# Attention: the values' high and low halves side by side, two matmuls per head for the weighted sum in place of three, half batches in two banks

**Trace summary.** One profiled execution on the slowest core, in us unless ns is written; L12 is line 12 of the kernel. 1 busy time (PEld: TensorE's weight loads), 2 busy tenths in 40 slices (PEclk: granted clock), 3 DMA queues, 4 the chain that ended last, 5 costly groups with the idle time before them and its releaser, 6 DMA issues.

```text
span 770.1 us, 19083 instructions
## 1 busy us (share of the span) xinstructions
PE 681.0 (88%) x5965; PEld 461.4 (60%) x5966; DVE 497.8 (65%) x1052; ACT 439.1 (57%) x837; POOL 350.9 (46%) x402
## 2 busy tenths in 40 slices
PE   3579999999999499989999999999998899648886
PEld 2447767766766355554666666655656799535553
DVE  6868878888886787542233332333777888867775
ACT  3468877887878454424555555554343433148884
POOL 3055655665666106720334444314660475325552
PEclk9879999999999679998999999999999999859998
DMA  6633434344330004431355554536652360000011
GB/s 192 212 100 96 136 106 118 113 115 125 105 102 30 22 11 137 158 79 35 115 170 155 172 164 151 175 119 212 203 194 89 109 227 1 0 1 8 29 34 42
DMA packets 76115, 83.98 MB, mean 109 GB/s; under 512 B 28578, under 2 KB 61218, under 8 KB 76068
## 3 DMA queue, kind: packets, MB, share of 16 engines
q1 hardware_dynamic: 72996, 74.98, 31.8%
q0 software_dynamic: 3072, 8.39, 3.2%
HBM read 43.90 MB, written 29.10 MB: 95 GB/s over the span
## 4 chain that ended last, share of the span: by engine, by line
PE 57%; DVE 21%; issue 9%; ACT 7%; POOL 2%; DMA 2%; DVEq 1%; ACTq 1%; POOLq 0%; PEldq 0%; PEld 0%; SPq 0%
PE ps L1648 5%; PE ps L1650 5%; PE ps L1649 5%; PE ps L1698 5%; PE ps L1767 5%; PE ps L1700 4%; PE ps L1699 4%; DVE smax L1165 3%; PE ps L1768 2%; PE ps L1710 2%; PE ps L1575 2%; PE ps L1590 2%; PE ps L1577 2%; PE ps L1591 2%; PE ps L1555 2%
## 5 line engine op out<-in xcount | busy, mean ns | idle before, releaser
L732 POOL TENSOR_TENSOR plo<-probs,phi 128x512 f16<-128x512 f32 x96 | 115.9, 1217 | 87.0 <-ACT probs L898 86.3
L1297 DVE SCALAR_TENSOR_TENSOR act<-ps,sil 128x512 f32<-128x512 f32 x71 | 48.9, 689 | 121.2 <-ACT sil L934 121.1
L895 ACT ACTIVATE phi<-ps 128x512 f16<-128x512 f32 x128 | 77.4, 605 | 37.0 <-PE ps L1591 33.7
L934 ACT ACTIVATE sil<-ps 128x512 f32<-128x512 f32 x71 | 42.3, 595 | 95.1 <-PE ps L1700 57.5
L774 POOL TENSOR_TENSOR kvs<-wstage 128x512 f32<-128x512 f32 x32 | 42.1, 1317 | 114.4 <-DMA wstage<-in_keys 79.5
L1165 DVE TENSOR_REDUCE smax<-ps 128x4 f32<-128x512 f32 x128 | 85.7, 681 | 9.1 <-PE ps L1577 8.9
L940 ACT ACTIVATE ahi<-act 128x512 f16<-128x512 f32 x71 | 44.7, 630 | 60.9 <-DVE act L1297 60.9
L898 ACT ACTIVATE probs<-ps 128x512 f32<-128x512 f32 x128 | 77.1, 603 | 2.0 <-POOL plo L732 1.9
L1301 DVE TENSOR_TENSOR alo<-act,ahi 128x512 f16<-128x512 f32 x71 | 49.4, 696 | 43.0 <-ACT ahi L940 43.0
L1698 PE MATMUL ps<-whi,xsT 128*128 x156 | 60.4, 387 | 4.1 <-issue 4.0
L1575 PE MATMUL ps<-mqk,c 128*128 128x512 f16 x128 | 50.6, 395 | 15.2 <-issue 8.1
(11 more groups left out here) (252 smaller groups left out, 2015.7 us busy)
## 6 DMA issues: line engine op xcount, KB each, us to landing
wstage<-in_experts SPq DMA_DIRECT2D x32, 384.0 KB, 3.3
kv_rows<-kvs SPq DMA_DIRECT2D x32, 384.0 KB, 2.5
kv<-kv_rows SPq DMA_DIRECT2D x16, 768.0 KB, 4.4
y_rows<-ys SPq DMA_DIRECT2D x39, 128.0 KB, 1.7
x_rows<-zeros SPq DMA_DIRECT2D x7, 640.0 KB, 4.8
wstage<-in_experts SPq DMA_DIRECT2D x16, 192.0 KB, 2.4
ctxT<-in_ctxT SPq DMA_DIRECT2D x8, 256.0 KB, 3.0
qst<-qhi SPq DMA_DIRECT2D x16, 128.0 KB
```

The lines of the kernel that those rows point to most:

```text
L732: pool.tensor_tensor(plo[:, tr % 4, :], probs[:, tr % 2, :], phi[:, tr % 4, :], ALU.subtract).then_inc(plo_ready[0], 1)
L895: a.activation(phi[:, tr % 4, :], ps[:, 2 + tr % 2, :], ACT.Exp, scale=SCALE)
```

**Starting point.**

| what | before |
|---|---|
| median of three runs | 773.29 us |
| the profiled execution: its time, its span | 771.99 us, 770.1 us |
| TensorE matmul busy, all stages | 681.0 us, 88% |
| VectorE busy | 497.8 us, 65% |
| ScalarE busy | 439.1 us, 57% |
| GpSimd busy | 350.9 us, 46% |
| TensorE, VectorE busy between 80 and 100 us (attention) | 19.41 us, 16.74 us |

**Reference program.**

```python
k = k.reshape(b, LKV, G, HD).transpose(0, 2, 1, 3)
v = v.reshape(b, LKV, G, HD).transpose(0, 2, 1, 3)
scores = jnp.einsum('bgrqd,bgkd->bgrqk', q, k) / jnp.sqrt(jnp.float32(HD))
...
w = jax.nn.softmax(scores, axis=-1)
out = jnp.einsum('bgrqk,bgkd->bgrqd', w, v)
out = out.reshape(b, H, LQ, HD).transpose(0, 2, 1, 3).reshape(b, LQ, HID)
return out @ Wo.T + bo
```

**Patch.** The high parts of a head's values, the column of ones and the low parts now lie side by side, 17 columns. The high weights are multiplied by all 17 at once, the low weights by the first nine. A head thus has two matmuls in place of three, and its low sums lie in eight columns of their own, which VectorE has to add. As 32 heads of 17 columns don't fit a bank, the first 16 heads of every batch go to bank 4 and the last 16 to bank 5. VectorE takes a half batch at steps 1, 5, 9 and 13, with a copy, a reciprocal, an addition and a product. TensorE waits, ahead of each half, for VectorE to have read the same half of the batch before. The memsets of two tensors become one.

```diff
--- before.py
+++ after.py
@@ -48,6 +48,7 @@
 KVBUF = 8
 YSB = 3
 HH = HD // 2
+VW = 2 * HD + 1
 PAIRED = HD * HH + HH * HH
 CHUNKS = LH * KC
 KV_LAG = 3
@@ -240,8 +241,9 @@
         bias2n = over("bias2n", [2, BW], F16)
         bias = over("bias", [P, BW], F16)
         kz = [over(f"kz{i}", [P, G, 2 * S], F16) for i in range(2)]
-        vhi = [over(f"vhi{i}", [P, 2, G, HD + 1], F16) for i in range(2)]
-        vlo = [over(f"vlo{i}", [P, 2, G, HD + 1], F16) for i in range(2)]
+        vals = [over(f"vals{i}", [P, 2, G, VW], F16) for i in range(2)]
+        vhi, vlo = ([vals[i][:, :, :, o:o + HD + 1 - h] for i in range(2)] for h, o in enumerate((0, HD + 1)))
+        osum = over("osum", [P, NH // 2, HD], F32)
         ctxT = [over(f"ctxT{i}", [P, KC, 2 * S], F32) for i in range(2)]
         xn = over("xn", [P, 2, D], F32)
         xhi = over("xhi", [P, KC, 2 * S], F16)
@@ -389,7 +391,8 @@
         xn_ready, small_full, small_free, hi_ready = sem("xn_ready"), sem("small_full"), sem("small_free"), sem("hi_ready")
         mqk_ready, mkq_ready = sem("mqk_ready"), sem("mkq_ready")
         max_row = [sem(f"max_row{i}") for i in range(2)]
-        s_done, max_done, st_done, exp_done, pv_done, att_done = (sem(n) for n in ("s_done", "max_done", "st_done", "exp_done", "pv_done", "att_done"))
+        s_done, max_done, st_done, exp_done, pv_done, att_done, sums_taken, sums_added = (
+            sem(n) for n in ("s_done", "max_done", "st_done", "exp_done", "pv_done", "att_done", "sums_taken", "sums_added"))
         plo_ready = [sem("plo_ready_pool"), sem("plo_ready_dve")]
         whi_done, wlo_done = sem("whi_done"), sem("wlo_done")
         rows_ready, hi_kept, rows_kept, xt_full, logits_full = (sem(n) for n in ("rows_ready", "hi_kept", "rows_kept", "xt_full", "logits_full"))
@@ -710,8 +713,7 @@
             pool.memset(zeros[:], 0.0).then_inc(filled, 1)
             pool.memset(bias[:], 0.0).then_inc(filled, 1)
             for i in range(2):
-                pool.memset(vhi[i][:], 1.0).then_inc(filled, 1)
-                pool.memset(vlo[i][:], 0.0).then_inc(filled, 1)
+                pool.memset(vals[i][:], 1.0).then_inc(filled, 2)
                 pool.memset(kz[i][:].bitcast(F32), 0.0).then_inc(filled, 1)
                 pool.memset(qst[i][:].bitcast(F32), 0.0).then_inc(filled, 1)
             pool.wait_ge(act_setup, 3)
@@ -1173,18 +1175,25 @@
                         weight_scales()
                     if jr == 0 and s == 14:
                         ternary()
-                    if s in (5, 13):
-                        rel = -2 if s == 5 else -1
+                    if s in (1, 5, 9, 13):
+                        rel, half = divmod((1, 5, 9, 13).index(s), 2)
+                        rel -= 2
                         br = 2 * jr + rel
                         if 0 <= br < B:
-                            u = br % 2
-                            v.wait_ge(pv_done, (2 * j + rel + 1) * G)
-                            O = ps[:, 4 + u, 0:NH * (HD + 1)].rearrange("p (h d) -> p h d", h=NH)
-                            ch.link(v.reciprocal(rden[:].unsqueeze(2), O[:, :, HD:HD + 1]))
-                            v.tensor_tensor(att[u][:].rearrange("p (h d) -> p h d", h=NH), O[:, :, 0:HD],
-                                            rden[:].unsqueeze(2).to_broadcast([P, NH, HD]), ALU.mult).then_inc(att_done, 1)
-
-            pair_loop(v, pair, ch, 4)
+                            u, hs = br % 2, slice(half * NH // 2, (half + 1) * NH // 2)
+                            b = 2 * j + rel
+                            alone(v, pv_done, b * G + (half + 1) * (G // 2))
+                            O = ps[:, 4 + half, 0:NH // 2 * VW].rearrange("p (h d) -> p h d", h=NH // 2)
+                            v.tensor_copy(osum[:], O[:, :, HD + 1:VW]).then_inc(sums_added, 1)
+                            ch.step(v.reciprocal(rden[:, hs].unsqueeze(2), O[:, :, HD:HD + 1]))
+                            alone(v, sums_added, b * 4 + (half * 2 + 1))
+                            v.tensor_tensor(osum[:], O[:, :, 0:HD], osum[:], ALU.add).then_inc(sums_added, 1)
+                            alone(v, sums_added, b * 4 + (half * 2 + 2))
+                            ch.wait()
+                            v.tensor_tensor(att[u][:].rearrange("p (h d) -> p h d", h=NH)[:, hs, :], osum[:],
+                                            rden[:, hs].unsqueeze(2).to_broadcast([P, NH // 2, HD]), ALU.mult).then_inc(att_done, 1)
+
+            pair_loop(v, pair, ch, 6)
             meet(v, attention_done)
 
 
@@ -1543,7 +1552,7 @@
                             bank_free(idx, i)
                             pe.transpose(M[0:NH, 0:S], smax[u][:], ident).then_inc(small_full, 1)
                         elif what == "turn":
-                            pe.wait_ge(att_done, 2 * j + rel + 1)
+                            pe.wait_ge(att_done, 4 * j + 2 * (rel + 1))
                             bank_free(idx, i)
                             for c in range(KC):
                                 mm = pe.transpose(M[:, c * S:(c + 1) * S], att[rel % 2][:, c * P:(c + 1) * P], ident)
@@ -1593,14 +1602,16 @@
                     ve, vr = n - LAG_V, nr - LAG_V
                     if 0 <= vr < B * G:
                         u, g, par = vr // G % 2, vr % G, vr // 16 % 2
+                        if g % (G // 2) == 0 and vr >= G:
+                            half = g // (G // 2)
+                            alone(pe, att_done, 4 * j + (2 * ((vr - jr * 16) // G) + half - 1))
                         pe.wait_ge(plo_ready[0 if on_pool(vr) else 1], lows_before(j, vr - jr * 16, vr) + 1)
                         for r in range(HPG):
-                            h = HPG * g + r
-                            o = ps[:, 4 + u, h * (HD + 1):(h + 1) * (HD + 1)]
+                            h = HPG * (g % (G // 2)) + r
+                            o = ps[:, 4 + g // (G // 2), h * VW:(h + 1) * VW]
                             hi, lo = phi[:, vr % 4, r * S:(r + 1) * S], plo[:, vr % 4, r * S:(r + 1) * S]
-                            pe.matmul(o, hi, vhi[par][:, u, g, :], start=True, stop=False)
-                            pe.matmul(o, hi, vlo[par][:, u, g, :], start=False, stop=False)
-                            mm = pe.matmul(o, lo, vhi[par][:, u, g, :], start=False, stop=True)
+                            pe.matmul(o, hi, vals[par][:, u, g, :], start=True, stop=False)
+                            mm = pe.matmul(o[:, 0:HD + 1], lo, vals[par][:, u, g, 0:HD + 1], start=False, stop=True)
                         mm.then_inc(pv_done, 1)
 
             pair_loop(pe, pair)
```

**After the run.** Run time stayed within half a per cent, up by 0.43%.

The changed kernel takes 774.29 us, the median of 20 runs (771.5 to 776.4), against 771.16 us for 20 runs of the kernel before (768.21 to 775.71). The ratio is 1.0043 with a 95% interval of 1.003 to 1.0055: 3.3 us slower (0.0043 x 771.16), clear of the noise but small.

What follows compares the result with a forecast made beforehand. The prediction took TensorE and VectorE to take turns on attention's path. Of TensorE's 13 us saved it counted 9, of VectorE's 32 us added 14: net 5 us longer, 778 us, 8 times in 10 between 765 and 788 us.

Steps and rivals of the forecast that it cites:

- the 0.5% that was held most likely to be passed: Whole kernel: slower by over 0.5% had chance 0.51, within 0.5% 0.22, faster by over 0.5% 0.27.
- TensorE's term: Attention: of 13 us of matmul work saved on TensorE, 9 us were counted as shortening the path.
- TensorE's work: Weighted sum: four of twelve matmuls fall away, 0.10 us a step, 13 us over 128 steps.
- the wider first matmul: Weighted sum: widening a head's first matmul from 9 to 17 columns was put at nothing.
- the step that failed most: Attention path: 9 of TensorE's 13 us count, as some steps wait for others already.
- VectorE's work: Division of the sums: four instructions per half batch add 2.0 us a batch with waits, 32 us over 16 batches.
- The halved reciprocal: VectorE's half batch: the reciprocal, 346 ns for a whole batch, was put at about 0.32 us.
- The wait of the product for the sum: VectorE's half batch: the product idles 0.22 us waiting for the sum, twice a batch.
- the second term that was too large: Attention path: of VectorE's 32 us added, 14 reach the path and 18 fill idle time.
- The strongest way to the other side: Attention: VectorE's additions fall wholly into idle time and TensorE keeps 11 of 13 us, giving 762 us.
- Banks and TensorE's new wait ahead of each half: Weighted sum: both cost nothing, as a half is read at step 5 and overwritten from step 10.

**Why the prediction came out as it did.**

**The main cause of the measured outcome.** The kernel became 3.3 us slower (ratio 1.0043) because the change moves work from TensorE to VectorE, and a microsecond more on VectorE costs about half a microsecond there while a microsecond less on TensorE gives back 0.1 to 0.3 us. The copy and the addition of the low sums, 32 times 0.58 us of VectorE, cost 11 to 12 us: with them left out and all else as changed the kernel took 764.1 us for 774.3, and with the third matmul per head put back 767.0 for 778.9. Against that stand 4.6 us gained by dividing in half batches (the kernel with three matmuls and no additions, 767.0 us for 772.7) and 1.4 to 3.7 us gained by the four matmuls that a step is spared. The three prices close on the whole by construction, as each is the difference of two of the same kernels. The length of a pair of batches in steady attention is an account of its own, from one profile of each kernel: taken as eight equal pairs, an estimate, the additions cost 7.3 us, the matmuls are worth 2.3 to 2.5 us and half batches 1.8 us, and the net is 3.0 us. The 4 us by which the whole times make the additions dearer lie outside the steady pairs. In the profiles of these two kernels without additions TensorE's granted clock was 1.00 between 40 and 60 us, where it was 0.74 to 0.91 in all others, and how much of the 11 us, and of the 4.6 us, belongs to that is open.

**Direction and sum.** Slower was forecast at 778 us, 4.7 us over the median then known, 773.29 us of three executions. The measured 3.3 us lies on that side, and 774.29 us in the range of 765 to 788, though the change is smaller than the 0.5% that was held most likely to be passed. That the net came near is luck in good part: TensorE's term was too high by 5 us or more and VectorE's by 7 us, and as they bear opposite signs the errors cancel. The starting median was high too; 20 executions gave 771.16 us.

**TensorE's work.** The prediction read the twelve matmuls of a step's weighted sum in 0.30 us, counted 0.10 us a step or 13 us in all, and took the wider first matmul for free. That was right: the eight take 0.20 us, and TensorE's busy time fell by 11.7 us.

**How much of it reaches the path: the step that failed most.** The prediction counted 9 of TensorE's 13 us as reaching the path. Dropping the same matmuls from the kernel before, with nothing else changed, gave 1.4 us (interval 0.1 to 2.8); in the changed kernel they are worth 3.7 us, and by the pair lengths 2.3 to 2.5 us in every case. TensorE looked full, 19.47 us of 20, but what it no longer works it waits. With the matmuls dropped and VectorE's work as it was, TensorE's idle time between 60 and 240 us rose from 7.0 to 15.1 us, and its waits for VectorE's row maxima from 3.5 to 9.7 us. In the changed kernel the idle time is 18.5 us and these waits are 11.3 us. The sign was there before: VectorE had 16 to 17.3 us of 20, and a step's scores wait for its maxima. The Trainium skill, "Perfetto Trace Analysis", section "Identifying the Most-Contended Engine", says that matmul busy time is a poor measure of how near TensorE is to its limit. That fits this case: a row busy for 19.47 us of 20 gave at most 3.7 us for 11.7 us of work taken off it.

**VectorE's work.** The prediction put four instructions for each half batch in place of two for a whole one at 2.0 us more a batch, 32 us in all. A visit, VectorE's work on one half batch, took 1.09 us in the trace, from 179.73 to 180.82 us, where products were not stretched. That is 2.18 us a batch for 0.72 us, so 1.5 us more and 23 us in all. Busy time rose by 19.8 us; that includes the stretched products below but not the wait inside each visit. The halved reciprocal took 242 ns where the prediction supposed 320 ns, and the instructions overlap their neighbours: the copy of 276 ns is followed 0.19 us later by the reciprocal. Adding means overstates a row of short instructions. The wait of the product for the sum, estimated at 0.22 us, measured 0.19 us.

Timeline of VectorE after, a half batch at step 9:

```profile
179.73 0.27 DVE L1187 COPY osum<-ps 128x128 f32<-128x128 f32 x1
179.92 0.23 DVE L1188 RECIPROCAL rden<-ps 128x16 f32<-128x16 f32 x1
180.10 0.29 DVE L1190 TENSOR_TENSOR osum<-ps,osum 128x128 f32<-128x128 f32 x1
180.58 0.29 DVE L1193 TENSOR_TENSOR att<-osum,rden 128x128 f32<-128x128 f32 x1 [0.19 <-DVE osum L1190]
180.82 0.48 DVE L1154 SCALAR_TENSOR_TENSOR X<-ps,gates,X 128x256 f32 x1
```

**How much of VectorE's work reaches the path: the second term that was too large.** The prediction let 14 us of 32 reach the path. All that VectorE's part changes (additions and half batches together, with the matmuls as before the change) comes to +7.0 us (778.9 us for 772.7, 1.0091 for 1), or 5.5 us by the pair lengths, of 23 us: the prediction's share was 0.44, the measured one 0.30 or less. The end of each visit at step 9 shows one place where it goes: the update of x behind it used to wait 1.0 us for TensorE, and there it starts at once.

**Half batches.** The prediction gave them no term of their own. With three matmuls and no additions they made the kernel 4.6 us faster (0.994, 0.9921 to 0.9959); the steady pairs show 1.8 us of it. A reading that fits in part, argued and not isolated: visits at steps 1 and 9 of a pair fall where VectorE waits anyway, and only those at steps 5 and 13 count, 0.51 us each for 0.72 us, so 16 x 0.21 = 3.4 us. By the same sum 1.09 us a visit gives 16 x 0.37 = 5.9 us for the kernel with three matmuls and additions, which measured 7.0 us, and 5.5 us by the pair lengths. With the early visits moved to steps 3 and 11 the kernel took 777.1 us, 10.2 us more, and a pair 1.37 us more. Of that, 0.92 us is one split of the expert weights that now runs into a subtraction of GpSimd and takes 1.87 us for 0.95 us, and 0.55 us is the wait for TensorE's output product that the visit no longer fills. The second supports the reading; the first is a matter of its own.

**What was not foreseen: the stretched product.** Its operands moved from PSUM and SBUF to SBUF and SBUF, and its mean was 398 ns for 292 ns when the sum was put into PSUM instead. With only that changed the kernel took 771.8 us, a ratio of 0.9987 for 1.0043, and a pair 27.19 us for 27.44. So a part of the additions' cost, 2 to 6 us, is VectorE and GpSimd holding each other up and not the additions themselves. The prediction priced the product by its length alone, and without this price the change would have been about neutral.

**The strongest way to the other side**, additions wholly in idle time and 11 of 13 us kept, failed on both counts: the additions cost 7 to 12 us and the matmuls gave less than 4. Banks and TensorE's new wait ahead of each half were counted as free, and that held: they lie inside the kernel that was 4.6 us faster, and no weighted sum of the changed kernel is seen waiting for VectorE's reading of a half. What TensorE does wait for is the divided batch that it transposes, 3.1 us between 60 and 240 us.

**What to carry to other kernels.**

Where two engines are both over 80% busy in a stage, price a saving on one of them by what the other would then hold back: taking 13 us off a matmul row that is full to 97% gave 1.4 to 3.7 us, while VectorE, at 83%, charged 0.4 to 0.6 of each us added (7.3 us in the steady pairs, 11 to 12 us in the whole kernel, for the 32 x 0.58 us of the additions). Ask at which place in an in-order queue new work stands: ahead of an existing wait it can be free, as was a visit of 0.51 us that shortened the wait behind it by 0.55 us. When an instruction reads two operands from SBUF, or is moved, look at what GpSimd does at that moment: one collision a pair, 0.92 us, was the greater part of the cost of moving two visits by two steps. And compare a part of the kernel that all versions run at the same granted clock, beside the total.

**What the runs showed of the hardware.**

- A VectorE product of 128x128 f32 with two SBUF operands took 291 ns at its shortest and 1280 ns when it met a GpSimd subtraction; with one operand in PSUM it took 290 to 294 ns in all 32 cases. GpSimd's own mean rose from 1217 to 1274 ns.
- A VectorE split of 128x768 with two SBUF operands took 0.95 us clear of GpSimd and 1.87 us when it started 0.10 us behind a GpSimd subtraction of 1.16 us; GpSimd's next subtraction started 1.79 us behind the first. Moving two visits of VectorE by two steps changed which instructions meet in this way, and the mean of the splits rose from 1011 to 1248 ns.
- Matmuls of 9 and of 17 columns started 25 ns apart alike, at a granted clock of 1.00.
- TensorE's granted clock between 40 and 60 us, a mean of its two levels of 2.4 GHz (1.00) and 1.2 GHz, was 0.74 in the profile of the kernel before, 0.83 in that of the kernel after, 0.91 with the third matmul back, and 1.00 in the two without additions and with the visits at steps 1 and 9. The difference begins ahead of the first weighted sum: between 40 and 44.5 us it was 0.62 in the kernel before and 1.00 with three matmuls and no additions. One profile each doesn't tell whether that is chance. It may be part of why the total times differ by more than eight times the pair lengths do (767.0 against 772.7 us is 5.6 us; 8 x 0.22 is 1.8 us).
